# One-hot lanes in a PSUM bank and scatter sums added set by set, in a graph layer on one core

## The chip, the cores and the metric

The kernel runs on one core of one Trainium2 chip. The metric is the device time of one execution in microseconds (us); the median of three runs stands for the kernel.

## What is computed

A graph layer over 12500 nodes of 128 features and 400000 edges that are sorted by destination. The core of the reference, shortened:

```python
h = jnp.maximum(_layernorm(x, axis=-1), 0.0)
xs, xd = h[src], h[dst]
att = jax.nn.sigmoid(xs @ W_att[:d] + xd @ W_att[d:] + b_att)
messages = (xs @ W_msg + b_msg) * att
aggregated = jax.ops.segment_sum(messages, dst, num_segments=num_nodes)
gi = aggregated @ W_ih.T + b_ih
gh = h @ W_hh.T + b_hh
r = jax.nn.sigmoid(i_r + h_r)          # thirds of gi and gh
z = jax.nn.sigmoid(i_z + h_z)
n = jnp.tanh(i_n + r * h_n)
h_new = (1.0 - z) * n + z * h
return x + gamma * (h_new - mean) * rsqrt(var + BN_EPS) + beta
```

## The kernel before, in words

A first phase (to about 227 us) normalises the nodes and makes a table with one row per node: the message vector and the node's part of the score. It also sorts out the edge lists. The edges are then handled in two ways, side by side, in 53 units of 40 steps. Every engine has its own program, written out over the same units and steps; semaphores alone hold them together.

*Sparse part.* The nodes 0 to 5843 get their messages by gathering. Their first 1480 tiles of 128 edges are spread over the steps (`tile_at`), about 28 in a unit; 10 tiles are a group, 40 tiles a set. For a tile t, POOL gathers 128 table rows with an indirect DMA into a ring of ten (line 782), ACT makes the gates of the tile with a sigmoid over a window of 64 destinations (`gate`, line 906), DVE multiplies them by "is this edge's destination that lane" (`mask`, line 1193, which compares the constant `lane` in SBUF with `set_rel`), and PE sums the gated rows over the tile's edges (`scatter`, line 1450, a matrix product into 64 columns). Ten scatters of a group add up in PSUM. The groups alternate between banks 5 and 6. Then DVE adds the 64 columns to the aggregate in SBUF at an offset that it reads from a table (`add_group`, line 1201), three tiles after the group's last (`GROUP_LAG`).

*Dense part.* The last 52 blocks of 128 nodes get theirs by full matrices: for a pair of edge tables DVE makes one-hots in bf16, by comparing a constant lane pattern with each edge's key. `lo_hots` (line 1172) compares `lane_lo` with 8 pairs' source index within 128, 128x1024 elements; `key_hots` (line 1179) compares `lane_key`, 98 lanes x 2, with 16 keys, 128x1568 elements. There are 8 batches of both in a block, 416 in all, into two buffers each. PE multiplies the two one-hots (`build`, line 1460) into counts in banks 0 to 3. DVE multiplies the counts by the dense gates which ACT made ahead (`keep_pairs`, line 1209; `dense_gate`, line 910), and PE multiplies the outcome with the message table over 98 row tiles, spread over 36 steps of the next unit (`block_part`, line 1465, into bank 4). ACT may overwrite a part of a gate buffer when PE has done that part of the block matmuls (`block_parts`).

*GRU.* 98 jobs (52 dense blocks, 46 column tiles of the sparse aggregate) go through PE, ACT and DVE in up to three of five slots of a unit (`GRU_AT` and its followers). `gru_jobs` writes the order out before the program is built, from the count of groups that are added by a given step (`groups_before`). A gather job waits on PE for `groups_added`.

SP issues the loads of a set two sets ahead, once the scatters of a set are done, and the loads and stores of the GRU's tiles. After the units the batch statistics follow, and a last phase that normalises and writes the output, from about 2546 us.

Banks of PSUM in the units: 0 to 3 counts, 4 block sums, 5 and 6 scatter sums, 7 GRU.

Of the kernel before, what the change touches and what calls it, by code (L numbers as in the profile page):

```python
# [5 lines left out]
F32 = mybir.dt.float32  # L6
# [8 lines left out]
P = 128  # L15
# [20 lines left out]
PARTS = 36  # L36
PARTS_AT = 3
DENSE_AT = 7
GROUP_LAG = 3
GRU_AT = (2, 10, 18, 26, 33)  # L40
RZ_AT = (8, 16, 23, 32, 39)
U_AT = (10, 18, 25, 34, 40)
# [27 lines left out]

def groups_before(u, s):

    return GROUPS if u == BLOCKS and s > LAST_TILES + GROUP_LAG else max(0, tiles_before(u, s) - GROUP_LAG - 1) // GROUP


def groups_needed(j):
# [51 lines left out]
def gnn_program(nc, x, src, dst, W_msg, b_msg, W_att, b_att, W_ih, b_ih, W_hh, b_hh, gamma, beta, out):  # L128
# [51 lines left out]
    with ExitStack() as ctx:  # L180
# [6 lines left out]
        def sems(name, n):  # L187
            return [sem(f"{name}{i}") for i in range(n)]
# [128 lines left out]
        AM_BANK, SP_BANK, GRU_BANK = 4, 5, 7  # L317

        def ps_rows(b, j):
            return ps[:, 2 + 2 * b + j // 2, (j % 2) * 256:(j % 2) * 256 + WIDE]  # L320
# [5 lines left out]
        def ps_quad(q):  # L326

            return ps[:, 2 * (q % 2):2 * (q % 2) + 2, :].rearrange("p b (t k) -> p (b t) k", t=2)[:, :, 0:KEYS].rearrange(
                "p t (h w) -> p h t w", w=2)

        def turn_bank(e):

# [52 lines left out]
        set_loaded = sems("set_loaded", 2)  # L385
        keys_loaded = sems("keys_loaded", 2)
        score_loaded = sems("score_loaded", 2)
        gathered = sems("gathered", ROWS_RING)
        gates_ready = sem("gates_ready")
        masks_ready = sem("masks_ready")  # L390
# [77 lines left out]
        def keys_ready(engine, b):  # L468

            engine.wait_ge(keys_loaded[b % 2], 32 * (b // 2 + 1))  # L470
# [37 lines left out]
        def _(sp):  # L508
# [133 lines left out]
            for u in range(UNITS):  # L642
                if u and u + 1 < BLOCKS:
                    sp.wait_ge(pairs_built, u * (2 * BEATS))
                    load_keys(u + 1)
                if u + 2 < BLOCKS:
                    sp.wait_ge(gates_dense, u + 1)
                    load_score(u + 2)
                for s in range(STEPS_U):
                    t = tile_at(u, s)  # L650
                    if t is not None and t % SET == 0 and t and t // SET + 1 < SETS:
                        sp.wait_ge(tiles_summed, t)
                        load_set(t // SET + 1)
                    k = job_at(u, s, NEW_AT)
                    if k is not None:
                        after_new(k)
                    if u == BLOCKS - 1 and s == NEW_BACK_AT:
                        sp.wait_ge(block_parts, PARTS * (BLOCKS - 2) + free_part(BLOCKS - 2, D0 + (BLOCKS - 2) * P) + 1)
                        sp.dma_start(part(D0 + P, (BLOCKS - 3) * P), hn_dram[:, P:(BLOCKS - 2) * P]).then_inc(new_back, 16)
                    for c in x_parts(u - 1, s) if u >= BLOCKS - 1 else ():  # L660
                        sp.wait_ge(block_parts, PARTS * (u - 1) + s - PARTS_AT + 1)
                        load_x_again(c)
                    if u == BLOCKS and s == LAST_TILES + GROUP_LAG + 1:
                        sp.wait_ge(groups_added, GROUPS)
                        sp.dma_start(part(D0, P), hn_dram[:, 0:P]).then_inc(new_back, 16)

# [335 lines left out]
        def _(dve):  # L1002
# [167 lines left out]
            def lo_hots(b, batch):  # L1170
                first = batch * BATCH
                nc.vector.tensor_tensor(  # L1172
                    lo_hot[:, batch % 2, :, :, :], lane_lo[:, :, :].unsqueeze(1).broadcast_to((P, BATCH // 2, P, 2)),
                    set_lo[:, b % 2, first:first + BATCH].rearrange("p (j w) -> p j w", w=2).unsqueeze(2).broadcast_to(
                        (P, BATCH // 2, P, 2)), ALU.is_equal)

            def key_hots(b, batch):
                first = 2 * batch * BATCH
                nc.vector.tensor_tensor(  # L1179
                    key_hot[:, batch % 2, :, :, :],  # L1180
                    lane_key[:, :].rearrange("p (h w) -> p h w", w=2).unsqueeze(1).broadcast_to((P, BATCH, HI, 2)),
                    set_key[:, b % 2, first:first + 2 * BATCH].rearrange("p (j w) -> p j w", w=2).unsqueeze(2).broadcast_to(
                        (P, BATCH, HI, 2)), ALU.is_equal).then_inc(hots_ready, 1)

# [10 lines left out]

            def add_group(g, base):

                dve.wait_ge(tiles_summed, g * GROUP + GROUP)
                wait_reuse(dve, groups_added, g)
                window = agg[:, bass.ds(base, WIN)]  # L1200
                nc.vector.tensor_tensor(window, ps[:, SP_BANK + g % 2, 0:WIN], window, ALU.add).then_inc(groups_added, 1)

            def keep_pairs(b, q):

# [20 lines left out]
            def gru_new(k, w, new, entry):  # L1225
# [7 lines left out]
                dve.wait_ge(gru_line, k * 4 + 4)  # L1233
                nc.vector.bn_stats(bn_all[:, entry, :], new).then_inc(new_done, 1)

            keys_ready(dve, 0)
            lo_hots(0, 0)
            key_hots(0, 0)
            bases = {}
            for u in range(UNITS):  # L1240
                builds = u < BLOCKS
                for s in range(STEPS_U):
                    beat, i = s // PER_BEAT, s % PER_BEAT
                    t = tile_at(u, s)
                    if t is not None:
                        if t % SET == 0:
                            set_ready(dve, t // SET)
                            g = max(0, t // GROUP - 1)
                            bases = dict(enumerate(group_bases(g, GROUPS_S - (t == 0), ENGINE.DVE), g))
                        mask(t)  # L1250
                        if t % GROUP == GROUP_LAG and t > GROUP:
                            add_group(t // GROUP - 1, bases[t // GROUP - 1])
                    if u == BLOCKS and s == LAST_TILES + GROUP_LAG:
                        bases = dict(enumerate(group_bases(GROUPS - 1, 1, ENGINE.DVE), GROUPS - 1))
                        add_group(GROUPS - 1, bases[GROUPS - 1])
                    if s == 1 and u > 1:
                        keep_block(u - 2)
                    if i == 1 and beat and builds:
# [11 lines left out]
                            key_hots(b, batch)  # L1270
                    if i == 4 and builds:
                        keep_pairs(u, 2 * beat)
                    k = job_at(u, s, U_AT)
                    if k is not None:
                        gru_u(k, nodes_of(k)[1])
# [96 lines left out]
        def _(pe):  # L1372
# [72 lines left out]
            def scatter(t):  # L1445
                g = t // GROUP
                pe.wait_ge(masks_ready, t + 1)
                if t % GROUP == 0:
                    wait_reuse(pe, groups_added, g - 1)
                nc.tensor.matmul(ps[:, SP_BANK + g % 2, 0:WIN], row_ring[:, t % ROWS_RING, 0:D],  # L1450
                                 gate_ring[:, t % GATES_RING, :], start=t % GROUP == 0, stop=t % GROUP == GROUP - 1
                                 ).then_inc(tiles_summed, 1)

# [119 lines left out]
```

## Time and profile before

| | |
|---|---|
| median of 3 runs | 2604.01 us (2603.11 to 2608.52) |
| the profiled execution, its own time | 2602.26 us |
| its span in the profile | 2600.5 us |
| busy PE / DVE / ACT / POOL | 2193.2 / 2047.4 / 2023.9 / 1599.2 us |
| mean granted clock of TensorE | 0.939 |

The span is that of one execution as the hardware profiler took it; the time of the execution has 1.76 us more around it. A busy time counts an instruction from start to end; on DVE and PE the next one often starts before the one in front has ended, so busy times overlap. "Idle before" is put down to what was released last; "issue" is idle time for which the profile shows no releaser.

### The profile page before, as it was taken

How to read it: one execution, taken by the hardware profiler on the slowest of the kernel's cores; microseconds unless marked ns; L12 is line 12 of the kernel's file. 1: busy time of each engine (PE TensorE's matmuls, PEld its weight loads, DVE VectorE, ACT ScalarE, POOL GpSimd, SP SyncE). 2: the span in 40 equal slices, each digit the busy share in tenths (PEclk: the TensorE clock that was granted, in tenths of full speed). 3: DMA queues.
4: the chain of work that ended last, by engine and by line, in shares of the span. 5: the costliest groups of instructions: out<-in, count | busy, mean ns of one | idle time of the engine just before them, and what ended most of it. 6: DMA issues, size and time to landing. Idle time of an engine off the chain costs nothing.

```text
span 2600.5 us, 53903 instructions
## 1 busy us (share of the span) xinstructions
PE 2193.2 (84%) x18202; PEld 2064.2 (79%) x18202; DVE 2047.4 (79%) x4413; ACT 2023.9 (78%) x6980; POOL 1599.2 (61%) x1578
## 2 busy tenths in 40 slices
PE   3343889898989898999899998989999988989997
PEld 2333788888888888888888888888888888888887
DVE  3555888888888888888787878888888888888884
ACT  0229888888888888888888888888888888888853
POOL 4334666666666666666666666666666766666660
PEclk8665899999999999999999999999999999999999
DMA  5453222222222222222222222222222222222235
GB/s 143 132 167 89 49 55 51 55 52 52 54 53 53 54 54 52 53 53 55 51 54 52 56 53 53 54 53 53 53 54 53 53 52 53 52 56 51 52 116 191
DMA packets 167472, 171.57 MB, mean 66 GB/s; under 512 B 79461, under 2 KB 131735, under 8 KB 166943
## 3 DMA queue, kind: packets, MB, share of 16 engines
q0 software_dynamic: 49856, 102.96, 17.7%
q1 hardware_dynamic: 114564, 61.63, 9.1%
q10 hardware_dynamic: 2776, 3.52, 0.6%
q8 instruction: 147, 2.41, 0.4%
q14 instruction: 129, 1.06, 0.1%
HBM read 141.32 MB, written 26.65 MB: 65 GB/s over the span
## 4 chain that ended last, share of the span: by engine, by line
PE 56%; DVE 18%; ACT 15%; issue 8%; another core or an unknown queue 2%; DMA 0%; DVEq 0%; ACTq 0%
PE ps L1465 33%; ACT big L910 11%; PE ps L1450 10%; PE ps L1460 7%; DVE big L1209 6%; DVE gate_ring L1193 3%; ACT gate_ring L906 3%; DVE key_hot L1179 2%; PE ps L1471 2%; PE ps L1472 2%; DVE big L1138 1%; DVE lo_hot L1172 1%; PE ps L1473 1%; PE ps L1474 1%
## 5 line engine op out<-in xcount | busy, mean ns | idle before, releaser
L782 POOL DMA_INDIRECT row_ring<-node_table,set_idx x1480 | 1517.2, 1025 | 857.7 <-PE ps L1450 471.0
L910 ACT ACTIVATE big<-set_score,big 128x128 f32<-128x128 f32 x5096 | 1635.1, 389 | 342.8 <-PE ps L1465 291.8
L1465 PE MATMUL ps<-big 128*128 128x128 f32 x10192 | 1463.1, 283 | 8.9 <-issue 8.2
L1465 PEld LDWEIGHTS ps<-big 128*128 128x128 f32 x10192 | 1278.4, 194 | 12.3 <-issue 11.1
L1209 DVE TENSOR_TENSOR big<-ps,big 128x784 f32<-128x784 f32 x832 | 803.9, 966 | 37.0 <-remote 17.7
L1450 PE MATMUL ps<-gate_ring,row_ring 128*128 128x64 f32 x2960 | 572.8, 275 | 209.1 <-DVE gate_ring L1193 104.6
L1450 PEld LDWEIGHTS ps<-gate_ring,row_ring 128*128 128x128 f32 x2960 | 459.5, 195 | 310.0 <-DVE gate_ring L1193 157.7
L1193 DVE SCALAR_TENSOR_TENSOR gate_ring<-lane,set_rel,gate_ring 128x64 f32<-128x64 f32 x1480 | 417.4, 282 | 346.6 <-ACT gate_ring L906 231.2
L906 ACT ACTIVATE gate_ring<-set_win,row_ring 128x64 f32<-128x64 f32 x1480 | 484.6, 335 | 24.6 <-DMA row_ring<-node_table,set_idx 15.5
L1460 PE MATMUL ps<-key_hot,lo_hot 128*128 128x196 bf16 x3328 | 431.5, 252 | 27.5 <-DVE key_hot L1179 10.2
L1179 DVE TENSOR_TENSOR key_hot<-lane_key,set_key 128x1568 bf16<-128x1568 bf16 x416 | 402.7, 968 | 0.0
L1460 PEld LDWEIGHTS ps<-key_hot,lo_hot 128*128 128x128 bf16 x3328 | 314.8, 111 | 39.8 <-issue 36.5
L1172 DVE TENSOR_TENSOR lo_hot<-lane_lo,set_lo 128x1024 bf16<-128x1024 bf16 x416 | 284.8, 685 | 13.1 <-DMA set_key<-dense_key 13.1
L1421 PE MATMUL ps<-ident,big 128*128 128x128 f32 x98 | 22.8, 375 | 95.7 <-DVE big L1138 63.5
L1421 PEld LDWEIGHTS ps<-ident,big 128*128 128x128 f32 x98 | 14.9, 188 | 100.1 <-DVE big L1138 50.3
L1471 PE MATMUL ps<-h_blk,gates 128*128 128x128 f32 (+1 forms) x392 | 86.7, 307 | 0.5 <-DVE agg_blk L1215 0.5
L1471 PEld LDWEIGHTS ps<-h_blk,gates 128*128 128x128 f32 x392 | 67.9, 217 | 0.8 <-issue 0.6
L1149 DVE TENSOR_TENSOR big<-ps,big 128x260 f32<-128x260 f32 x48 | 18.2, 420 | 63.3 <-remote 50.5
L861 ACT ACTIVATE big<-ps 128x512 f32<-128x512 f32 (+1 forms) x25 | 14.7, 589 | 60.6 <-remote 32.1
L1430 PE MATMUL ps<-big 128*128 128x130 f32 x196 | 37.6, 355 | 24.2 <-ACT big L861 20.7
L773 POOL DMA_INDIRECT big<-in_src_dram,big x26 | 24.7, 949 | 50.9 <-DVE big L1057 43.5
L1430 PEld LDWEIGHTS ps<-big 128*128 128x128 f32 x196 | 35.1, 267 | 25.5 <-ACT big L861 21.5
(129 smaller groups left out, 970.7 us busy)
## 6 DMA issues: line engine op xcount, KB each, us to landing
row_ring<-node_table,set_idx POOLq DMA_INDIRECT x1480
big<-in_x_dram SPq DMA_DIRECT2D x48, 256.0 KB
h_blk<-hT_spill SPq DMA_DIRECT2D x97, 64.0 KB
node_table<-big SPq DMA_DIRECT2D x24, 258.0 KB
hT_spill<-big SPq DMA_DIRECT2D x24, 256.0 KB
out_dram<-big SPq DMA_DIRECT2D x24, 256.0 KB
set_win<-dst_scores SPq DMA_DIRECT2D x148, 32.0 KB
set_score<-dst_scores SPq DMA_DIRECT2D x52, 64.0 KB
```

The lines of the kernel that those rows point to most:

```text
L782: nc.gpsimd.indirect_dma_start(row_ring[:, t % ROWS_RING, :], None, table, bass.IndirectOffsetOnAxis(ap=set_idx[:, t // SET % 2, t % SET:t ...
L906: nc.scalar.activation(gate_ring[:, t % GATES_RING, :], set_win[:, t // SET % 2, t % SET // GROUP, :], ACT.Sigmoid, bias=row_ring[:, t % R ...
L910: return nc.scalar.activation(a_buf[b % 2][:, h, :], set_score[:, b % 2, :], ACT.Sigmoid, bias=m_all[:, h, D:ROW])
L1172: nc.vector.tensor_tensor(lo_hot[:, batch % 2, :, :, :], lane_lo[:, :, :].unsqueeze(1).broadcast_to((P, BATCH // 2, P, 2)), set_lo[:, b % ...
L1179: nc.vector.tensor_tensor(key_hot[:, batch % 2, :, :, :], lane_key[:, :].rearrange("p (h w) -> p h w", w=2).unsqueeze(1).broadcast_to((P, ...
L1193: nc.vector.scalar_tensor_tensor(out=hot, in0=lane[:, :], scalar=set_rel[:, t // SET % 2, t % SET:t % SET + 1], in1=hot, op0=ALU.is_equal, ...
L1209: nc.vector.tensor_tensor(a, ps_quad(q), a, ALU.mult).then_inc(pairs_kept, 1)
L1430: last = nc.tensor.matmul(ps_rows(r, j)[0:n, :], hbuf[:, r, j * P:j * P + n], w_table, start=True, stop=True)
L1450: nc.tensor.matmul(ps[:, SP_BANK + g % 2, 0:WIN], row_ring[:, t % ROWS_RING, 0:D], gate_ring[:, t % GATES_RING, :], start=t % GROUP == 0, ...
L1460: last = nc.tensor.matmul(ps_pairs(q, j), lo_hot[:, batch % 2, t // 2, :, t % 2], key_hot[:, batch % 2, t, :, :], start=True, stop=True)
L1465: return nc.tensor.matmul(ps[:, AM_BANK, 0:P], m_all[:, h, 0:D], a_buf[b % 2][:, h, :], start=h == 0, stop=h == HI - 1)
L1471: nc.tensor.matmul(both, gates[:, 3 + g, :], h, start=True, stop=False)
```

## The change

The second scatter bank, 6, becomes a bank of constants: before the units DVE copies the bf16 patterns `lane_lo` and `lane_key` into it as 128 and 98 words of 32 bits, and the 832 one-hot comparisons read their first input from there, as bf16. Their second input and their output stay in SBUF. The masks still compare `lane` in SBUF.

The four groups of a set now have 64 columns each of the one bank 5. They are added together, in the step of the next set's second tile, before its mask; the first add waits for the set's last scatter, and each add for the one before. PE doesn't scatter a set's first two tiles in their steps: it does tiles 0 and 1 in the step of tile 2, tiles 2 and 3 in that of tile 3, and goes on tile by tile; the first one waits until all four adds of the set before are done. The first set keeps its old steps. The offsets of a set's groups are loaded at the end of the step of its last tile. `groups_before` counts whole sets, so the slots of some GRU gather jobs change.

```diff
-GROUP_LAG = 3
+SET_LAG = 2
@@ groups_before
-    return GROUPS if u == BLOCKS and s > LAST_TILES + GROUP_LAG else max(0, tiles_before(u, s) - GROUP_LAG - 1) // GROUP
+    if u == BLOCKS and s > LAST_TILES + SET_LAG:
+        return GROUPS
+    return GROUPS_S * (max(0, tiles_before(u, s) - SET_LAG) // SET)
+
+def scattered_at(t):
+    k, i = t // SET, t % SET
+    if k == 0 or i > 3:
+        return (t,)
+    return ((), (), (t - 2, t - 1), (t - 1, t))[i]
@@ PSUM
+        def ps_window(g):
+            return ps[:, SP_BANK, (g % GROUPS_S) * WIN:(g % GROUPS_S + 1) * WIN]
+        ps_lane_lo = ps[:, LANE_BANK, 0:P]
+        ps_lane_key = ps[:, LANE_BANK, P:P + HI]
@@ sync
-                    if u == BLOCKS and s == LAST_TILES + GROUP_LAG + 1:
+                    if u == BLOCKS and s == LAST_TILES + SET_LAG + 1:
@@ vector: lo_hots, key_hots
-                    lo_hot[:, batch % 2, :, :, :], lane_lo[:, :, :].unsqueeze(1).broadcast_to((P, BATCH // 2, P, 2)),
+                    lo_hot[:, batch % 2, :, :, :], ps_lane_lo.bitcast(BF16).rearrange("p (l w) -> p l w", w=2).unsqueeze(1).broadcast_to(
+                        (P, BATCH // 2, P, 2)),
...
-                    lane_key[:, :].rearrange("p (h w) -> p h w", w=2).unsqueeze(1).broadcast_to((P, BATCH, HI, 2)),
+                    ps_lane_key.bitcast(BF16).rearrange("p (h w) -> p h w", w=2).unsqueeze(1).broadcast_to(
+                        (P, BATCH, HI, 2)),
@@ vector: add_group
-                dve.wait_ge(tiles_summed, g * GROUP + GROUP)
+                if g % GROUPS_S == 0:
+                    dve.wait_ge(tiles_summed, (g // GROUPS_S + 1) * SET)
                 wait_reuse(dve, groups_added, g)
                 window = agg[:, bass.ds(base, WIN)]
-                nc.vector.tensor_tensor(window, ps[:, SP_BANK + g % 2, 0:WIN], window, ALU.add).then_inc(groups_added, 1)
+                nc.vector.tensor_tensor(window, ps_window(g), window, ALU.add).then_inc(groups_added, 1)
@@ vector: before the units
+            dve.wait_ge(edges_kept, 11)
+            nc.vector.tensor_copy(ps_lane_lo, lane_lo[:, :, :].rearrange("p l w -> p (l w)").bitcast(F32))
+            nc.vector.tensor_copy(ps_lane_key, lane_key[:, :].bitcast(F32)).then_inc(lanes_kept, 1)
             keys_ready(dve, 0)
+            dve.wait_ge(lanes_kept, 1)
@@ vector: in the units
                         if t % SET == 0:
                             set_ready(dve, t // SET)
-                            g = max(0, t // GROUP - 1)
-                            bases = dict(enumerate(group_bases(g, GROUPS_S - (t == 0), ENGINE.DVE), g))
+                        if t % SET == SET_LAG - 1 and t > SET:
+                            add_set(t // SET - 1, bases)
                         mask(t)
-                        if t % GROUP == GROUP_LAG and t > GROUP:
-                            add_group(t // GROUP - 1, bases[t // GROUP - 1])
...
+                    if t is not None and t % SET == SET - 1:
+                        bases = set_bases(t // SET)
@@ tensor: scatter
-                if t % GROUP == 0:
-                    wait_reuse(pe, groups_added, g - 1)
-                nc.tensor.matmul(ps[:, SP_BANK + g % 2, 0:WIN], row_ring[:, t % ROWS_RING, 0:D],
+                if t % SET == 0:
+                    wait_reuse(pe, groups_added, g)
+                nc.tensor.matmul(ps_window(g), row_ring[:, t % ROWS_RING, 0:D],
@@ tensor: in the units
-                    if t is not None:
-                        scatter(t)
+                    for of in scattered_at(t) if t is not None else ():
+                        scatter(of)
```

## Rows read from the trace of the kernel before

**Rows 1.** The profile's page, busy time by engine and the chain that ended last.
```profile
PE 2193.2 (84%) x18202; PEld 2064.2 (79%) x18202; DVE 2047.4 (79%) x4413; ACT 2023.9 (78%) x6980; POOL 1599.2 (61%) x1578
...
PE 56%; DVE 18%; ACT 15%; issue 8%; another core or an unknown queue 2%; DMA 0%; DVEq 0%; ACTq 0%
```

**Rows 2.** Busy time by stretches: PE, PEld, DVE, ACT, POOL, then clock and DMA.
```profile
400.00:800.00 400.00, 361.62 (x3054) 341.25 (x3053) 329.09 (x679) 337.80 (x1187) 257.95 (x255) 0.97 0.24 53
```

**Rows 3.** Waits from 400 to 2400 us: who waited for whom, total us, times, longest.
```profile
POOL row_ring L782 <- PE ps L1450: 401.7, 407, 2.8
ACT big L910 <- PE ps L1465: 261.1, 222, 4.3
...
DVE gate_ring L1193 <- ACT gate_ring L906: 199.7, 287, 2.5
...
DVE gate_ring L1193 <- issue: 98.6, 198, 2.6
PE ps L1450 <- DVE gate_ring L1193: 81.7, 141, 2.2
PE ps L1450 <- issue: 74.1, 128, 2.6
```

**Rows 4.** Timeline at 1678 us: start, us, engine, line, what.
```profile
1677.99 0.33 ACT L906 ACTIVATE gate_ring<-set_win,row_ring 128x64 f32<-128x64 f32 x1
...
1678.35 0.28 DVE L1193 SCALAR_TENSOR_TENSOR gate_ring<-lane,set_rel,gate_ring 128x64 f32<-128x64 f32 x1 [0.22 <-issue]
...
1678.69 0.43 PE L1450 MATMUL ps<-gate_ring,row_ring 128*128 128x64 f32 x2
```

**Rows 5.** The ring of gathered rows: ns min/median/max, starts; and who waited for it.
```profile
L782 POOL DMA_INDIRECT row_ring<-node_table,set_idx x1480: 938/944/2302, 206.9 to 2543.4; - x185
...
  DMA row_ring<-node_table,set_idx: 15.5, 9
```

**Rows 6.** DVE's lines one by one: ns min/median/max, first and last start.
```profile
L1172 DVE TENSOR_TENSOR lo_hot<-lane_lo,set_lo x416: 675/684/739, 226.9 to 2529.2; 128x1024 bf16<-128x1024 bf16 x139
...
L1179 DVE TENSOR_TENSOR key_hot<-lane_key,set_key x416: 909/968/1027, 227.5 to 2530.0; 128x1568 bf16<-128x1568 bf16 x139
...
L1209 DVE TENSOR_TENSOR big<-ps,big x832: 911/967/976, 235.4 to 2541.1; 128x784 f32<-128x784 f32 x167
...
L1201 DVEq FUSED_REGOPS  x148: 46/46/46, 256.2 to 2549.3; - x148
L1201 DVE TENSOR_TENSOR big<-ps,big x148: 209/218/226, 256.3 to 2549.4; 128x64 f32 x148
```

**Rows 7.** Timeline at 1204 us, gathers on POOL beside a one-hot.
```profile
1204.67 0.69 DVE L1172 TENSOR_TENSOR lo_hot<-lane_lo,set_lo 128x1024 bf16<-128x1024 bf16 x1
...
1204.90 1.27 POOL L782 DMA_INDIRECT row_ring<-node_table,set_idx  x1 [1.02 <-PE ps L1450]
...
1209.13 0.94 POOL L782 DMA_INDIRECT row_ring<-node_table,set_idx  x1 [0.30 <-issue]
```

**Rows 8.** Groups by line: busy us, mean ns, then idle before.
```profile
L782 POOL DMA_INDIRECT row_ring<-node_table,set_idx x1480 | 1517.2, 1025 | 857.7 <-PE ps L1450 471.0 <-issue 298.2 <-remote 51.1
```

**Rows 9.** Timeline at 226 us, the first one-hot and the wait before it.
```profile
226.88 0.69 DVE L1172 TENSOR_TENSOR lo_hot<-lane_lo,set_lo 128x1024 bf16<-128x1024 bf16 x1 [13.09 <-DMA set_key<-dense_key]
```

**Rows 10.** DVE's timeline at 558 and 1684 us, dependent steps and an add.
```profile
558.84 0.28 DVE L1228 TENSOR_TENSOR h_blk<-h_blk,n_blk 128x128 f32<-128x128 f32 x1
559.16 0.29 DVE L1230 TENSOR_TENSOR h_blk<-z_blk,h_blk 128x128 f32<-128x128 f32 x1
...
1684.16 0.22 DVE L1201 TENSOR_TENSOR big<-ps,big 128x64 f32 x1
1684.29 0.96 DVE L1179 TENSOR_TENSOR key_hot<-lane_key,set_key 128x1568 bf16<-128x1568 bf16 x1
```

**Rows 11.** Timeline at 1202 us, first and last pair of a GRU job on PE.
```profile
1202.28 0.39 PE L1471 MATMUL ps<-h_blk,gates 128*128 128x128 f32 x2
...
1203.39 0.39 PE L1474 MATMUL ps<-big,gates 128*128 128x128 f32 x2
```

More of the change, by code:

```diff
@@ L316, in gnn_program @@
         ps = ctx.enter_context(nc.psum_tensor("ps", [P, 8, 512], F32))
-        AM_BANK, SP_BANK, GRU_BANK = 4, 5, 7
+        AM_BANK, SP_BANK, LANE_BANK, GRU_BANK = 4, 5, 6, 7
         def ps_rows(b, j):
@@ L387, in gnn_program @@
         score_loaded = sems("score_loaded", 2)
+        lanes_kept = sem("lanes_kept")
         gathered = sems("gathered", ROWS_RING)
@@ L1196, in add_group, with set_bases, add_set @@
             def add_group(g, base):
-                dve.wait_ge(tiles_summed, g * GROUP + GROUP)
+                if g % GROUPS_S == 0:
+                    dve.wait_ge(tiles_summed, (g // GROUPS_S + 1) * SET)
                 wait_reuse(dve, groups_added, g)
                 window = agg[:, bass.ds(base, WIN)]
-                nc.vector.tensor_tensor(window, ps[:, SP_BANK + g % 2, 0:WIN], window, ALU.add).then_inc(groups_added, 1)
+                nc.vector.tensor_tensor(window, ps_window(g), window, ALU.add).then_inc(groups_added, 1)
+            def set_bases(k):
+                return group_bases(k * GROUPS_S, GROUPS_S, ENGINE.DVE)
+            def add_set(k, bases):
+                for i, base in enumerate(bases):
+                    add_group(k * GROUPS_S + i, base)
             def keep_pairs(b, q):
@@ L1234, in gru_new @@
                 nc.vector.bn_stats(bn_all[:, entry, :], new).then_inc(new_done, 1)
+            dve.wait_ge(edges_kept, 11)
+            nc.vector.tensor_copy(ps_lane_lo, lane_lo[:, :, :].rearrange("p l w -> p (l w)").bitcast(F32))
+            nc.vector.tensor_copy(ps_lane_key, lane_key[:, :].bitcast(F32)).then_inc(lanes_kept, 1)
             keys_ready(dve, 0)
+            dve.wait_ge(lanes_kept, 1)
             lo_hots(0, 0)
             key_hots(0, 0)
-            bases = {}
+            bases = ()
             for u in range(UNITS):
@@ L1247, in _ @@
                             set_ready(dve, t // SET)
-                            g = max(0, t // GROUP - 1)
-                            bases = dict(enumerate(group_bases(g, GROUPS_S - (t == 0), ENGINE.DVE), g))
+                        if t % SET == SET_LAG - 1 and t > SET:
+                            add_set(t // SET - 1, bases)
                         mask(t)
-                        if t % GROUP == GROUP_LAG and t > GROUP:
-                            add_group(t // GROUP - 1, bases[t // GROUP - 1])
-                    if u == BLOCKS and s == LAST_TILES + GROUP_LAG:
-                        bases = dict(enumerate(group_bases(GROUPS - 1, 1, ENGINE.DVE), GROUPS - 1))
-                        add_group(GROUPS - 1, bases[GROUPS - 1])
+                    if u == BLOCKS and s == LAST_TILES + SET_LAG:
+                        add_set(SETS - 1, bases)
                     if s == 1 and u > 1:
```

## The prediction, made before the change was run

> **What bounds the kernel now.** I read the busy shares first [rows 1]: PE 84%, DVE 79%, ACT 78% of the span. No engine is full, so a share says little. The chain of what ended last passes through all three: PE 56%, DVE 18%, ACT 15%, and 8% "issue" [rows 1]. The table by stretches shows where the time lies: from 400 to 2400 us there are five stretches alike, of which the first stands in [rows 2]; in 400 us PE is busy 362, DVE 329, ACT 338, at a granted clock of 0.97. Nearly all that the change touches runs in this stage.
>
> The waits of that stage say how the three hang together [rows 3]. ACT idles before the dense gates, for PE's block matmuls to free a buffer (261.1 us). DVE idles before the masks, 199.7 us for ACT's gate and 98.6 us under "issue". PE idles before the scatters, 81.7 us for the mask and 74.1 us under "issue". So it is a ring: block matmuls free the buffer, ACT makes dense gates and then the next gate, DVE the mask, PE the scatter and more block matmuls. The stretch at 1678 us shows one turn [rows 4]: gate at 1677.99, mask at 1678.35, scatter at 1678.69, each as the one before ends. POOL waits 401.7 us for scatters to free its ring of rows [rows 3], and ACT's waits for a gathered row are 15.5 us in 9 over the whole span [rows 5]: POOL is ahead by its ring's length and off the path.
>
> **The one-hots from PSUM.** 416 lo_hots take 684 ns at the median, 416 key_hots 968 [rows 6]. The price of a column comes from two adds with an fp32 input in PSUM: 784 columns in 967 ns, 64 in 218 [rows 6]. The slope is (967 - 218) / 720 = 1.04 ns a column, the fixed part 218 - 64 x 1.04 = 151 ns. The one-hots go at half that slope: (684 - 151) / 1024 = 0.52 and (968 - 151) / 1568 = 0.52 ns an element, which I read as two bf16 elements at a time, each pair one 32-bit word.
>
> No row shows a bf16 read from PSUM, so I bound its cost. From above, one element at a time as the adds do: 1024 x 1.04 + 151 = 1216 ns and 1568 x 1.04 + 151 = 1782 ns, which is +532 and +814, 1.346 us a batch, x416 = 560 us of DVE work. From below, zero: the same fixed part of 151 ns fits the adds that read PSUM and the one-hots that don't, so PSUM has no start-up price here, and a gain has no room, since the one-hots are hardly stretched today (675 to 739 and 909 to 1027 ns [rows 6]). I take zero: the adds fetch a 32-bit word of PSUM every 1.04 ns, and a word holds a pair. The Trainium skill has a rule against the change: "VectorE: DVE Perf Modes", § "The perf-mode tier table (the rule you actually need)", puts a tensor_tensor with any PSUM operand at one element a cycle, by which the sum is the upper end, 560 us. The Trainium skill's "Vector Engine (DVE) Microarchitecture Reference", § "5.1 Performance modes — why throughput varies by op and dtype", asks for the paired mode only 16-bit operands at unit step, wherever they lie, by which the sum is zero. No row so far decides between the two.
>
> What the move may free is POOL: a gather that begins 0.23 us into a lo_hot takes 1.27 us, one clear of one-hots 0.94 [rows 7]. The median is 944 ns and the mean 1025 [rows 5, 8], so the stretching is 1480 x 81 ns = 120 us. If all of it goes, POOL waits 120 us longer for scatters on top of the 401.7, and nothing ends earlier: worth nothing here. If POOL had no lead, the prize would be the 15.5 us that ACT waits for rows.
>
> The two copies that fill the bank, 128 and 98 columns at about 0.3 us (as the 128-column operations in [rows 10]), stand in front of the wait for the first keys, where DVE idles 13.09 us [rows 9]. They cost nothing; without that wait, 0.6 us.
>
> **The adds set by set.** There are still 148, and still one load of bases per set. Today the instruction behind an add starts 0.13 us after it [rows 10], as they overlap. Four in a row wait for each other. The nearest rows are the GRU update's dependent steps, 0.32 us from start to start at a duration of 0.28 [rows 10], so 0.04 behind the end: an add would take 218 + 40 = 258 ns, and 304 if the register step of 46 ns ahead of each [rows 6] falls behind the wait too. A burst is 3 x 258 (or 304) + 130 = 0.90 to 1.04 us, against 4 x 0.13 = 0.52 spread over the set: 0.38 to 0.52 us more, 14 to 19 us over 37 sets.
>
> The burst stands ahead of the mask of a set's second tile; behind it on DVE are that mask, pair products and the next one-hots. PE needs that mask only with the third tile, and a tile comes every (2543.4 - 206.9) / 1480 = 1.58 us [rows 5], so the burst fits in front of PE's need. The later masks are up to 0.9 us late, less what DVE's idle time takes back: (199.7 + 98.6) us over 2000 / 1.58 = 1266 tiles is 0.24 us a tile. By the fourth tile, where PE asks for the newest mask again, 0.4 us may be left. So: 0 if idle time takes it all, 37 x 0.4 = 15 us if that remainder counts, 37 x 1.04 = 38 us if the burst falls on the path in full. I take 8, half of the middle case, since DVE mostly waits for ACT. The burst's new wait, for the set's last scatter, should be met when it is reached: a scatter begins 0.34 us behind its mask [rows 4], and this one lies two tiles back.
>
> **The scatters moved.** PE passes two tile steps without a mask and does two scatters in each of the next two. Its idle time before scatters is (81.7 + 74.1) / 1266 = 0.12 us a tile: two free tiles in 37 sets are 9 us, four are 18, and 0 if PE only waits later. I take 4. Holding back two scatters holds back two gathers by up to two tiles, 3.2 us; POOL makes one in 0.94 + 0.30 = 1.24 us [rows 7] against 1.58 a tile, and a ring of ten tiles lies ahead. Nothing, and a row that came late would be ACT's wait, then the mask's.
>
> **GRU jobs.** By the two versions of groups_before, 27 of the 46 gather jobs take a later slot; the last moves into unit 52. A job is 12 matmul passes, whose pairs start from 1202.28 to 1203.39 us, so 1.5 us of PE with the last pair [rows 11]. It is added there and taken from the unit before: 0 to +1.5 us, taken as 0. SP's load behind the last add comes one step earlier; nothing waits for it there.
>
> **Sum.** One-hots 0, POOL 0, adds +8, scatters -4, jobs 0: +4 us on the profiled execution's 2602.26, so 2606. That execution lies 1.75 us under the median of the runs, 2604.01, and I count 0.2%, about 5 us, as what a measurement of this kernel can tell from no change. The forecast is no change, 2606; its own range is 2597 to 2615.
>
> **Rivals.**
> 1. *DVE becomes the bound*: a PSUM operand takes the one-hots to one element at a time. The 416 batches lie between 226.9 and 2529.2 us [rows 6], where DVE idles 298.3 x 2302 / 2000 = 343 us by its waits at the masks. 560 us of work leave 217 with all of that used (2819) and 560 with none (3162); I take nine tenths used, 2602 + 251 = 2853. It decides from about 343 us, 0.82 us a batch. For it: every PSUM read here goes at one element a column. Against: all of them are fp32, one word each. By the Trainium skill's tier table, cited above, this is the case. Chance 0.15.
> 2. *The burst counts*: the late masks reach PE in every set and idle time doesn't take them back, because it falls at other tiles. +15 to +38 us with nothing won from the scatters, say 2622. For it: DVE holds 18% of the chain. Against: 287 waits of DVE for ACT in 2000 us. It decides from 0.14 us a set (5 us). Chance 0.23.
> 3. *The free steps count*: PE runs on for two tiles in each set, frees buffers sooner, and ACT's waits shrink; -9 to -18 us, say 2590. For it: ACT's 261.1 us hang on PE's block matmuls alone. Against: the fourth tile's mask ties PE to the ring again. Chance 0.20.
> 4. *POOL isn't freed*: the stretching comes from the masks, which keep two SBUF inputs, and gathers stay at 1025 ns. The time is my forecast's, for nothing hangs on it; it shares the forecast's 0.42.
>
> **Chances and range.** Forecast and rival 4 0.42, rival 1 0.15, rival 2 0.23, rival 3 0.20. Of rival 3 nearly all is faster and a little of the forecast too; of the forecast's own range the upper end is slower: faster 0.22, same 0.38, slower 0.40. Rival 1 left out leaves 0.15 out and little room besides: the range goes from all gains and no loss, 2602 - 18 = 2584, to the full burst with nothing won, 2602 + 38 = 2640.
>
> **What would show it.** Medians of lo_hot and key_hot within 20 ns of 684 and 968 are right, near 1216 and 1782 are rival 1. The mean gather near 950 ns, POOL's wait for scatters some 100 us longer and the span unmoved show POOL off the path. Adds should come in fours, 0.26 to 0.30 us apart. PE's idle time before scatters well under 156 us with ACT's wait for block matmuls smaller is rival 3; larger, with DVE's idle time less, rival 2. I am wrong in kind if the stage moves by more than 40 us while the one-hots keep their length.

## The result and the profile after

The changed kernel takes 2633.85 us at the median of six runs (2630.80 to 2638.94), the kernel before 2603.65 (2600.45 to 2608.52) beside it: a ratio of 1.0118 [1.0102, 1.0133], 30 us slower. That is inside the range (2584 to 2640) and outside the likeliest case, 2606 with its own range to 2615.

The page of the changed kernel, to be read against [rows 1]: busy time by engine, and the chain that ended last.
```profile
PE 2209.4 (84%) x18202; PEld 2087.6 (79%) x18202; DVE 2056.9 (78%) x4415; ACT 2023.2 (77%) x6980; POOL 1488.1 (57%) x1578
...
PE 56%; DVE 20%; ACT 13%; issue 7%; another core or an unknown queue 3%; DMA 0%; DVEq 0%; ACTq 0%
```
In a span 33 us longer, DVE and ACT are busy as long as before to 10 us, so for them the loss is waiting. POOL is busy 111 us less. PE, at the same 18202 matmuls, is busy 16 us longer and idle 16 us longer. The first stretch of the stage has the count of every engine down by a per cent or so (PE 3054 to 3014 instructions), against [rows 2]. The mean granted clock of the profiled execution is 0.933, that of before 0.939; but four executions of the change at 0.938 to 0.943 took 2630.80 to 2636.82 us, so the clock isn't the loss.

The same stretch of the table by stretches, after (PE, PEld, DVE, ACT, POOL, clock, DMA):
```profile
400.00:800.00 400.00, 358.00 (x3014) 340.52 (x3013) 326.67 (x674) 333.09 (x1169) 237.03 (x251) 0.96 0.24 52
```

The one-hots did not change. DVE's lines one by one, after, against [rows 6] (ns min/median/max, first and last start):
```profile
L1189 DVE TENSOR_TENSOR lo_hot<-ps,set_lo x416: 675/684/692, 226.3 to 2558.6; 128x1024 bf16<-128x1024 bf16 x139
...
L1197 DVE TENSOR_TENSOR key_hot<-ps,set_key x416: 909/966/971, 226.9 to 2559.4; 128x1568 bf16<-128x1568 bf16 x139
```
684 and 966 ns are the medians of before to 2 ns. The first and last start say where the 30 us went: the first lo_hot is 0.6 us earlier, the last 29.4 us later, so all of it lies in the units. Within a set, it lies at the start: from the second set to the last but one, counted from mask to mask, the first ten tiles of all sets together take 577.5 us for 551.0 before, the other thirty 1645.7 for 1647.2.

Gathers and adds as groups by line and form, after, against [rows 8] (busy us, mean ns, then idle before by releaser):
```profile
L799 POOL DMA_INDIRECT row_ring<-node_table,set_idx x1480 | 1405.8, 950 | 996.6 <-PE ps L1482 592.1 <-issue 312.2 <-remote 54.6
...
L1221 DVE TENSOR_TENSOR big<-ps,big 128x64 f32 x148 | 33.1, 224 | 27.8 <-remote 7.8 <-PE ps L1482 5.5
```
The mean gather fell from 1025 to 950 ns. The adds are 224 ns long, but now have 27.8 us of idle time in front of them.

DVE's timeline at 1569 us, after: the second tile's mask would follow the first's; four adds stand between (start, us; the adds are drawn as one line).
```profile
1569.32 0.29 DVE L1212 SCALAR_TENSOR_TENSOR gate_ring<-lane,set_rel,gate_ring 128x64 f32<-128x64 f32 x1 [2.52 <-ACT gate_ring L923]
1569.52 1.29 DVE L1221 TENSOR_TENSOR big<-ps,big 128x64 f32 x4
1570.73 0.30 DVE L1212 SCALAR_TENSOR_TENSOR gate_ring<-lane,set_rel,gate_ring 128x64 f32<-128x64 f32 x1
```
A burst is 1.29 us from its first start to its last end; three gaps from start to start and one add of 224 ns make that, so the gap is (1.29 - 0.224) / 3 = 0.355 us. Over all 37 bursts the median gap is 0.356 us.

Waits from 400 to 2400 us, after, against [rows 3]:
```profile
POOL row_ring L799 <- PE ps L1482: 499.2, 386, 4.5
ACT big L927 <- PE ps L1497: 285.3, 210, 4.5
...
DVE gate_ring L1212 <- ACT gate_ring L923: 184.2, 247, 2.9
...
PE ps L1482 <- DVE gate_ring L1212: 93.9, 155, 2.2
DVE gate_ring L1212 <- issue: 86.7, 189, 1.5
...
PE ps L1482 <- issue: 36.5, 69, 2.5
PE ps L1492 <- DVE big L1238: 27.5, 37, 3.4
...
PE ps L1492 <- issue: 11.5, 21, 1.9
```
The lines of L1492 belong to `build`, the pair products. Their counterparts before, not among the rows ahead of the prediction, and one more line that an experiment is read against:
```profile
DVE big L1209 <- remote: 13.5, 24, 2.5
...
PE ps L1460 <- DVE big L1209: 6.7, 15, 0.7
...
PE ps L1460 <- issue: 5.5, 12, 0.7
```
PE's wait before scatters fell by 25 us (81.7 + 74.1 = 155.8 to 93.9 + 36.5 = 130.4), and its wait before pair products rose by 27 (12.2 to 39.0), where the line named is DVE's `keep_pairs`. What the free steps won, PE gave back at pair products. ACT's wait for the block matmuls grew by 24 us, from 261.1, but not in every run that loses time, as the experiments show. POOL waits 97 us longer for scatters and nothing ends earlier for it.

### The profile page after: what moved, and what is told of

Read it like the earlier page. It is cut to its first block, busy times and chain, and to the rows that moved or that the text cites. A ratio compares the mean times of both kernels' runs of the same rounds, so it can differ in the third digit from the quotient of the medians.

```text
span 2633.2 us, 53721 instructions
## 1 busy us (share of the span) xinstructions
PE 2209.4 (84%) x18202; PEld 2087.6 (79%) x18202; DVE 2056.9 (78%) x4415; ACT 2023.2 (77%) x6980; POOL 1488.1 (57%) x1578
## 4 chain that ended last, share of the span: by engine, by line
PE 56%; DVE 20%; ACT 13%; issue 7%; another core or an unknown queue 3%; DMA 0%; DVEq 0%; ACTq 0%
PE ps L1497 33%; ACT big L927 10%; PE ps L1482 9%; PE ps L1492 8%; DVE big L1238 7%; DVE gate_ring L1212 3%; ACT gate_ring L923 2%; DVE key_hot L1197 2%; PE ps L1503 2%; PE ps L1504 2%; DVE big L1155 1%; PE ps L1505 1%; DVE lo_hot L1189 1%; PE ps L1506 1%
## 5 line engine op out<-in xcount | busy, mean ns | idle before, releaser
L799 POOL DMA_INDIRECT row_ring<-node_table,set_idx x1480 | 1405.8, 950 | 996.6 <-PE ps L1482 592.1
L1482 PE MATMUL ps<-gate_ring,row_ring 128*128 128x64 f32 x2960 | 559.5, 275 | 188.1 <-DVE gate_ring L1212 115.0
L923 ACT ACTIVATE gate_ring<-set_win,row_ring 128x64 f32<-128x64 f32 x1480 | 484.3, 334 | 27.2 <-DMA row_ring<-node_table,set_idx 16.7
L1492 PE MATMUL ps<-key_hot,lo_hot 128*128 128x196 bf16 x3328 | 433.8, 253 | 57.7 <-DVE big L1238 32.3
L1197 DVE TENSOR_TENSOR key_hot<-ps,set_key 128x1568 bf16<-128x1568 bf16 x416 | 401.8, 966 | 0.0
L1492 PEld LDWEIGHTS ps<-key_hot,lo_hot 128*128 128x128 bf16 x3328 | 313.7, 110 | 75.7 <-issue 72.4
L1189 DVE TENSOR_TENSOR lo_hot<-ps,set_lo 128x1024 bf16<-128x1024 bf16 x416 | 284.2, 683 | 11.8 <-DMA set_key<-dense_key 11.8
L1462 PE MATMUL ps<-big 128*128 128x130 f32 x196 | 37.2, 352 | 30.3 <-ACT big L878 27.4
L1504 PE MATMUL ps<-agg_blk,gates 128*128 128x128 f32 x208 | 55.4, 361 | 0.0
```

Of the source, the lines that this page charges most:

```text
L799: nc.gpsimd.indirect_dma_start(row_ring[:, t % ROWS_RING, :], None, table, bass.IndirectOffsetOnAxis(ap=set_idx[:, t // SET % 2, t % SET:t ...
L923: nc.scalar.activation(gate_ring[:, t % GATES_RING, :], set_win[:, t // SET % 2, t % SET // GROUP, :], ACT.Sigmoid, bias=row_ring[:, t % R ...
L1189: nc.vector.tensor_tensor(lo_hot[:, batch % 2, :, :, :], ps_lane_lo.bitcast(BF16).rearrange("p (l w) -> p l w", w=2).unsqueeze(1).broadcas ...
L1197: nc.vector.tensor_tensor(key_hot[:, batch % 2, :, :, :], ps_lane_key.bitcast(BF16).rearrange("p (h w) -> p h w", w=2).unsqueeze(1).broadc ...
L1482: nc.tensor.matmul(ps_window(g), row_ring[:, t % ROWS_RING, 0:D], gate_ring[:, t % GATES_RING, :], start=t % GROUP == 0, stop=t % GROUP == ...
L1492: last = nc.tensor.matmul(ps_pairs(q, j), lo_hot[:, batch % 2, t // 2, :, t % 2], key_hot[:, batch % 2, t, :, :], start=True, stop=True)
```

## Experiments

Three theories stood at the start. T1: the burst of adds counts. T2: the held-back scatters cost, either because the freed steps leave PE idle and the doubled ones are late (2a) or because the rings behind them run out (2b). T3: the lanes in PSUM cost. The kernels ran in three groups on three chips, on which the kernel before took 2601.40, 2561.49 and 2566.15 us; across groups only ratios to the kernel before on the same chip are compared. No trace of the kernel before was taken on the second and third chip; waits there are read against another run of the same chip where there is one.

**The first one-hot input back in SBUF** (against the change), run on two of the chips.
```diff
-  ps_lane_lo.bitcast(BF16) ... (P, BATCH // 2, P, 2)
+  lane_lo[:, :, :].unsqueeze(1).broadcast_to((P, BATCH // 2, P, 2))
-  ps_lane_key.bitcast(BF16) ... (P, BATCH, HI, 2)
+  lane_key[:, :].rearrange("p (h w) -> p h w", w=2).unsqueeze(1).broadcast_to((P, BATCH, HI, 2))
```


> The changed kernel with the one-hots' first input back in SBUF; everything else as changed. Theory 1 (the burst of four dependent adds on DVE, 1.29 us, takes the 30 us): the lanes cost nothing, so 2630 to 2638. Theory 2 (the held-back scatters take them, by the rings of rows and gates): the same, 2630 to 2638. Theory 3 (the PSUM lanes take them, by some contention that the one-hots' own length does not show): 2600 to 2608. By all three the mean gather goes back from 950 to about 1025 ns.

> The changed kernel with the one-hots' first input in SBUF, once more, beside the run above. If the PSUM lanes cost some 6 us: 1.008 to 1.0105, clear of the run above. If they cost nothing and the first difference was chance: 1.011 to 1.013, as above.

Measured: 1.0095 [1.0078, 1.0111], 2627.12 us, and 1.0100 [1.0078, 1.0122], 2589.27 us. So most of the loss, some 25 us of 30, has nothing to do with where the lanes lie. In the first run PE waits 37.2 us at pair products, nearly as in the change; ACT waits 243.5 us for the block matmuls, less than before the change:
```profile
ACT big L927 <- PE ps L1495: 243.5, 208, 5.1
...
PE ps L1490 <- DVE big L1236: 21.9, 33, 3.2
...
PE ps L1490 <- issue: 15.3, 21, 2.3
```
The mean gather went back to 1031 and 1038 ns. The row of the second run (busy us, mean ns, idle):
```profile
L799 POOL DMA_INDIRECT row_ring<-node_table,set_idx x1480 | 1535.8, 1038 | 818.8 <-PE ps L1480 429.8 <-issue 313.3 <-remote 38.5
```

**The change itself again**, on the second and third chip, for a ratio there.

> The changed kernel once more, on the chip of the three below, to set it against the run with the lanes in SBUF (ratio 1.0095 to the kernel before, interval 1.0078 to 1.0111). If the PSUM lanes cost nothing: 1.008 to 1.011, as that run. If they cost some 6 us: 1.011 to 1.013, as the changed kernel showed at first (1.0118).

> The changed kernel, on the same chip as the next run, to part the lanes from the rest: 1.011 to 1.013 (it gave 1.0118 and 1.0122).

Measured: 1.0122 [1.0100, 1.0145], 2592.58 us, and 1.0125 [1.0101, 1.0149], 2597.78 us. Three results of the change lie at 1.0118 to 1.0125, two without the lanes at 1.0095 and 1.0100. The difference, 0.0024 or about 6 us, has the same sign each time, and the intervals overlap: it isn't settled that the lanes cost anything, and with one-hots of the same length no row shows how they would.

**Held-back scatters alone** (against the kernel before: alternating banks, adds as they were).
```diff
+def scattered_at(t): ...          # as in the change
-                    if t is not None:
-                        scatter(t)
+                    for of in scattered_at(t) if t is not None else ():
+                        scatter(of)
```


> The kernel before with the scatters of a set's first two tiles held back as in the change; lanes in SBUF, adds group by group, two banks. Theory 1: no loss, rather the gain that the free steps may bring, 2588 to 2606. Theory 2: all or most of the loss, 2622 to 2636. Theory 3: 2600 to 2608.

Measured: 1.0058 [1.0041, 1.0075], 2617.17 us, 15.8 us slower. This is the step for which the prediction had a gain of 4. Busy time, and its waits from 400 to 2400 us:
```profile
PE 2210.5 (84%) x18202; PEld 2082.7 (79%) x18202; DVE 2044.6 (78%) x4413; ACT 2024.5 (77%) x6980; POOL 1602.3 (61%) x1578
```
```profile
ACT big L918 <- PE ps L1473: 284.4, 218, 4.6
...
PE ps L1458 <- DVE gate_ring L1201: 85.0, 151, 3.3
PE ps L1458 <- issue: 59.6, 101, 1.9
...
PE ps L1468 <- DVE big L1217: 15.2, 28, 2.2
PE ps L1468 <- issue: 12.3, 22, 1.5
```
PE's pattern in the change is here without its adds or its lanes: less wait before scatters (144.6 for 155.8) and more before pair products (27.5 for 12.2). From the second set to the last but one, PE's wait at pair products in the steps of a set's tiles 0 to 2 is 14.4 us, for 1.2 before and 28.8 in the change: it belongs to the held steps. But the two places together are only 4 us, and PE's busy time is 17 us longer than the 2193.2 of before. The granted clock of this execution is 0.935 for 0.939, which may be a part of that; the four executions of this run lie at 0.935 to 0.942, the nine of the kernel before at 0.931 to 0.943, so the clock doesn't explain the median. The waits shown don't add up to the 15.8 us.

**The set-by-set adds alone** (against the change: sets alternate between banks 5 and 6, no scatter is held back, lanes in SBUF).
```diff
-            return ps[:, SP_BANK, (g % GROUPS_S) * WIN:...]
+            return ps[:, SP_BANK + g // GROUPS_S % 2, (g % GROUPS_S) * WIN:...]
-                    wait_reuse(pe, groups_added, g)
+                    wait_reuse(pe, groups_added, g - GROUPS_S)
-                    for of in scattered_at(t) if t is not None else ():
-                        scatter(of)
+                    if t is not None:
+                        scatter(t)
```


> The adds set by set as in the change, but sets alternate between banks 5 and 6, so no scatter is held back and PE never waits for the adds of the set just done; lanes in SBUF. Theory 1: the burst alone, 2622 to 2640. Theory 2: no loss, 2600 to 2608. Theory 3: 2600 to 2608.

Measured: 1.0034 [1.0013, 1.0055], 2611.01 us, 9.6 us slower. PE's wait for DVE at pair products, 8.8 us, is close to the 6.7 of before; ACT's for the block matmuls is 270.3:
```profile
ACT big L925 <- PE ps L1489: 270.3, 228, 4.9
...
PE ps L1484 <- DVE big L1234: 8.8, 18, 0.8
```
So the pair products' waits go with the held-back scatters and not with the burst. The two parts add up: 15.8 + 9.6 = 25.4 us, and both together (lanes in SBUF) took 25.7 on the same chip. None of these three times lies in a range that was expected of it: each theory had put the whole loss down to one cause.

**The burst made twice as long** (against the change: four more dependent adds, into a scratch tile, ahead of the real ones; extra work, nothing left out).
```diff
+            dve.wait_ge(tiles_summed, (k + 1) * SET)
+            for i in range(GROUPS_S):
+                wait_reuse(dve, burned, k * GROUPS_S + i + 1)
+                nc.vector.tensor_tensor(burn[:, :], ps_window(k * GROUPS_S + i), burn[:, :], ALU.add).then_inc(burned, 1)
+            dve.wait_ge(burned, (k + 1) * GROUPS_S + 1)
...               # `burn` in SBUF, cleared before the units, and the semaphore `burned`
```


> The changed kernel with four more dependent adds of the same shape, into a scratch tile that nothing reads, ahead of the four real ones: the burst grows from 1.29 to about 2.7 us, 37 times 1.4 us = 52 us of DVE. Theory 1: most of it passes through to the time, 2665 to 2690. Theory 2: the burst is hidden as the first one is, 2634 to 2645; theory 3 the same.

Measured: 1.0250 [1.0233, 1.0267], 2665.41 us. Against the change's 1.0118 that is 0.0132, 34 us. DVE's timeline at 1580 us, and the two groups of adds by line:
```profile
1580.82 1.00 DVE L1234 TENSOR_TENSOR burn<-ps,burn 128x64 f32<-128x64 f32 x4 [2.40 <-remote]
1581.95 1.29 DVE L1223 TENSOR_TENSOR big<-ps,big 128x64 f32 x4
```
```profile
L1223 DVE TENSOR_TENSOR big<-ps,big 128x64 f32 x148 | 33.3, 225 | 20.0 <-DVE big L1223 0.7 <-issue 0.3
L1234 DVE TENSOR_TENSOR burn<-ps,burn 128x64 f32<-128x64 f32 x148 | 32.9, 222 | 19.1 <-remote 9.0 <-PE ps L1490 6.1
```
The scratch adds put the real ones 1.13 us later, 42 us over 37 sets, and not the 52 expected. So about four fifths of an added microsecond reaches the end. A part of the 34 us may be the clock: the four executions lie at 0.924 to 0.931, those of the change at 0.928 to 0.943. The scratch adds, of the same shape and each waiting for the one before, start (1.00 - 0.224) / 3 = 0.259 us apart, and the real ones 0.356. What the real ones have and the scratch ones haven't is a window whose offset is read through a register. The wait for the last scatter has moved to the scratch adds (9.0 and 6.1 us).

**The adds in the order 0, 2, 1, 3** (against the change: the second and the fourth wait for no add just in front of them; the GRU's waits for groups are rounded up to whole sets, and the last set keeps its order).
```diff
-            for i in range(GROUPS_S):
-                add_group(g + i, bases[i])
+            for i, n in ((0, 0), (2, 0), (1, 2), (3, 2)) if k < SETS - 1 else ((0, 0), (1, 1), (2, 2), (3, 3)):
+                add_group(g + i, bases[i], g + n)
```


> The changed kernel with the four adds in the order 0, 2, 1, 3, of which the second and the fourth wait for nothing, as windows two groups apart share no column (the last set keeps the old order); the burst falls from 1.29 to about 0.86 us. If the burst's length passes to the time as the doubled burst's did (35 of 52 us): 37 x 0.43 x 0.67 = 11 us less, 1.0075 to 1.009. If only a burst longer than the present one counts: 1.011 to 1.013.

Measured: 1.0088 [1.0068, 1.0109], 2586.65 us, against 1.0125 for the change on the same chip. DVE's timeline at 1544 us, and the group by line:
```profile
1544.30 0.28 DVE L1212 SCALAR_TENSOR_TENSOR gate_ring<-lane,set_rel,gate_ring 128x64 f32<-128x64 f32 x1 [1.81 <-ACT gate_ring L923]
1544.50 0.84 DVE L1221 TENSOR_TENSOR big<-ps,big 128x64 f32 x4
1545.34 0.28 DVE L1212 SCALAR_TENSOR_TENSOR gate_ring<-lane,set_rel,gate_ring 128x64 f32<-128x64 f32 x1
```
```profile
L1221 DVE TENSOR_TENSOR big<-ps,big 128x64 f32 x148 | 26.3, 218 | 13.3 <-remote 5.6 <-PE ps L1483 2.5
```
The burst is 0.84 us for 1.29, 16.7 us less over 37 sets, and 0.0037, 9.5 us, came back: a little over half, where the run with the doubled burst passed on four fifths. That is T1 from the other side, at the edge of what the intervals part.

**Held-back scatters with longer rings** (against the run with held-back scatters alone).
```diff
-ROWS_RING = 10
+ROWS_RING = 14
-GATES_RING = 8
+GATES_RING = 12
```


> The run that only holds back scatters (ratio 1.0058), with a ring of 14 gathered rows in place of 10 and of 12 gates in place of 8. Theory 2a (two scatters a set, 0.22 us each, leave steps in which PE now waits at the next pair product, and add to steps in which it has no idle time; 37 x 0.44 = 16 us): unchanged, 1.004 to 1.008. Theory 2b (the held-back scatters keep gathers and gates from starting): the loss goes, 0.998 to 1.002.

Measured: 1.0048 [1.0029, 1.0068], 2573.08 us; the same loss as with short rings (1.0058) within the intervals. The waits at the pair products stay near those of the short rings, 13.1 us for 15.2 on PE:
```profile
ACT big L918 <- PE ps L1473: 238.0, 201, 4.3
...
PE ps L1468 <- DVE big L1217: 13.1, 20, 2.2
...
PE ps L1468 <- issue: 10.0, 20, 1.5
```
So 2b falls.

**Only the first tile held back**, done with the second (against the run with held-back scatters alone).
```diff
-    if k == 0 or i > 3:
+    if k == 0 or i > 1:
         return (t,)
-    return ((), (), (t - 2, t - 1), (t - 1, t))[i]
+    return ((), (t - 1, t))[i]
```


> The same run with only the first tile of a set held back, done with the second. Theory 2a: half the loss, 8 us, 1.002 to 1.004. Theory 2b: the rings have two tiles to spare in most sets, so the loss is nearly gone, below 1.0015. If any break of the one-by-one order costs a fixed amount: 1.004 to 1.007.

Measured: 0.9998 [0.9984, 1.0013], 2560.38 us. One tile held back costs nothing. Its waits:
```profile
ACT big L918 <- PE ps L1473: 261.8, 189, 4.3
...
PE ps L1468 <- issue: 8.7, 16, 1.0
...
PE ps L1468 <- DVE big L1217: 6.6, 14, 0.9
```
On the same chip, PE's wait at pair products is 23.1 us with two tiles held and long rings and 15.3 with one. ACT's wait for the block matmuls is 261.8 here, without a loss, and 238.0 there, with one: it is no sign of the loss. If each held tile cost its own work, one would have cost about half of 15. It is the second that costs, so 2a as a sum over tiles isn't borne out. The value lies where 2b was expected (below 1.0015), but the longer rings speak against 2b; neither form of the theory told both runs.

**The change with one tile held back** (against the change: the burst stands ahead of the first tile's mask).
```diff
-SET_LAG = 2
+SET_LAG = 1
...
-    if k == 0 or i > 3:
+    if k == 0 or i > 1:
         return (t,)
-    return ((), (), (t - 2, t - 1), (t - 1, t))[i]
+    return ((), (t - 1, t))[i]
...
-                        if t % SET == SET_LAG - 1 and t > SET:
+                        if t % SET == SET_LAG - 1 and t >= SET:
```

> The changed kernel with its burst one tile earlier, ahead of the mask of a set's first tile, so that PE holds back one scatter a set and does it with the second. If the second held tile is what costs 15 us (two held gave 1.0058, one held 0.9998) and the burst and the lanes keep theirs: 1.004 to 1.008. If the burst costs it all whenever PE waits for the adds, or if its wait for the last scatter is now met late: 1.010 to 1.016.

Measured: 1.0113 [1.0089, 1.0136], 2595.81 us, the second of the expected cases and not the smaller loss. The adds' group by line, from the slowest of its four executions (2606.34 us), says why they are no better placed:
```profile
L1221 DVE TENSOR_TENSOR big<-ps,big 128x64 f32 x148 | 33.2, 224 | 58.1 <-issue 16.8 <-PE ps L1482 15.0 <-remote 11.3
```
DVE idles 58.1 us before the adds, for 27.8 in the change: one tile earlier, the burst more often finds the set's last scatter not yet done. One held tile fewer on PE is paid for by more waiting on DVE. This run has both in one edit and doesn't tell their sizes apart.

**Gates one tile ahead** (against the kernel before: ACT makes the gate of tile t + 1 in the step of tile t; a test of the prediction's ring).
```diff
-                    if t is not None and t >= GATES_EARLY:
-                        gate(t)
+                    if t is not None and GATES_EARLY <= t + 1 < SPARSE:
+                        gate(t + 1)
```


> The kernel before with ACT making the gate of tile t + 1 in the step of tile t, so that the mask finds its gate ready; nothing of the change is in it. If the ring of ACT's gate, DVE's mask and PE's scatter is what sets the pace of the stage, as the prediction read it, DVE's waits for gates (200 us of 2000) shrink and the time falls, 2520 to 2590. If PE's own work sets it and the waits only fill what is left, nothing moves, 2596 to 2606.

Measured: 0.9987 [0.9970, 1.0003], 2558.88 us: no change that can be told. Its waits from 400 to 2400 us:
```profile
ACT big L910 <- PE ps L1465: 218.4, 190, 4.6
...
DVE gate_ring L1193 <- ACT gate_ring L906: 91.0, 139, 2.4
...
DVE big L1209 <- remote: 60.9, 69, 3.0
...
DVE gate_ring L1193 <- issue: 47.9, 83, 2.0
```
DVE's wait for gates halved, 298.3 to 138.9 us, and its wait at `keep_pairs` went from 13.5 to 60.9; on the same chip, the run with one tile held back has 283.0 and 11.0. The gate's lateness was not what set the pace: with half of that wait gone, DVE waits elsewhere. The ten executions have a granted clock of 0.928 to 0.935, the kernel before on this chip 0.934 to 0.948. So a gain of a few us may have been lost to the clock: the kernel before, 2561.49 at the median, took 2562.41 to 2565.74 us in its four executions at 0.934 and 0.935. No version that was run is faster than the kernel before by more than its interval.

## Why the prediction was right or wrong

*The one-hots from PSUM: right.* Zero was taken out of 0 to 560 us, and 684 and 966 ns say zero. Rival 1 falls. The rule of the Trainium skill, "VectorE: DVE Perf Modes", § "The perf-mode tier table (the rule you actually need)", one element a cycle for a tensor_tensor with any PSUM operand, differs from this trace: at one element a column the lo_hot would take 1216 ns, by the prediction's estimate, and it took 684. The measurement decides. The Trainium skill's "Vector Engine (DVE) Microarchitecture Reference", § "5.1 Performance modes — why throughput varies by op and dtype", agrees: 16-bit operands at unit step suffice. A loss of about 6 us beside the lanes, seen twice, is left open.

*POOL freed but worth nothing: right.* Gathers lost 75 ns in the mean of the 81 forecast, POOL's busy time 111 us of 120, and its wait for scatters took up 97. Rival 4 falls with its condition: the masks' two SBUF inputs did not keep the gathers long, and with the one-hots' lanes back in SBUF the stretching came back too. In the trace of before, gathers that overlap a one-hot average 1103 ns and the others 953; in that of the change, gathers that overlap a mask average 948 and the others 954. The Trainium skill, "SBUF — State Buffer", § "Who interferes with whom", has the same condition, that a DVE instruction with two SBUF inputs contends with a GpSimd instruction that reads SBUF, and for the one-hots the two means, 950 and 1038 ns, agree. For the masks, whose two inputs lie in SBUF too, the 948 and 954 ns do not; there the measurement decides.

*The adds set by set: the term came out near, 9.6 us for 8, but two of its parts were off.* The burst was to be 0.90 to 1.04 us and is 1.29: the starts lie 0.356 us apart and not 0.258 to 0.304. I had taken the gap behind a finished add from the GRU's steps, 0.04 us, plus 0.046 for the register step; it is 0.356 - 0.224 = 0.132 us. The first part was right, as the scratch adds show with 0.259 us from start to start; the window read through a register was mis-sized, at some 0.10 us and not 0.046. Against the 0.52 of single adds that is 0.77 us a set, 28 us, of which a third reached the end when the adds were changed alone. And the new wait for the last scatter, called met, is not always met: of 27.8 us before the adds, 7.8 are under remote and 5.5 under PE, 13.3 us or 0.36 us a set.

*The scatters moved: this is the step that failed.* It was taken at -4 with bounds of -18 and 0, "0 if PE only waits later". It had no loss end, and it measured +15.8 us. Half of the step was seen: PE's wait before scatters did fall, by 25 us in the change and 11 with held-back scatters alone. But PE then waits at its pair products, whose line names DVE's emptying of the counts' banks: 12.2 us before, 27.5 with held-back scatters alone, 39.0 in the change. Every run that holds back two tiles has 23 us or more there, and the runs with the adds alone and with one tile alone 12.4 and 15.3 (26.6 where one tile is held behind the burst). I read this as PE coming to the pair product earlier than DVE empties the banks; no run took that wait away, so this cause is argued and not shown. It isn't the whole of the loss either, as the waits of the run with held-back scatters alone come to 4 us of 15.8. ACT's wait for the block matmuls, a sign that the prediction named, doesn't go with the loss: it is 285.3 us in the change and 243.5 with the lanes in SBUF. Why one held tile costs nothing and two cost 15 us stays open. PE's busy time, 16 us longer in the changed kernel, may be in part the clock of the profiled execution: on the other two chips the change has 2197.1 us at 0.933 and 2187.1 at 0.940.

*Rings of rows and GRU jobs at nothing:* longer rings did not help, as said. The jobs' slots weren't tried alone; they are inside the run of the adds alone, so its 9.6 us are not the burst's for certain.

*The sum and the cases.* "No change" was wrong. Rival 2 has the place, 2622 with up to 2640, and its sign; but it is named after the burst, which alone gives 9.6 us. The 30 us are the adds (9.6), the held-back scatters (15.8) and some 6 beside the lanes, which the intervals leave open. That the time still lies inside the range is luck: the upper end was 38 us for a burst in full, and a loss for which the sum had no term took the room that the burst left. Rival 3 has its sign in one row, PE's wait before scatters, and not in the other, ACT's wait, nor in the time. The prediction's reading of the bound, one ring through ACT's gate, was too narrow as well: gates a tile ahead halve DVE's wait for them and the time stays within the interval.

## What to carry to other kernels

A step that an engine may skip is no gain until the next thing it waits for is named: look up whose buffer it asks for next, and give a moved step a loss end as well as a gain end. Small operations that were single and overlapped cost their full dependent gap when they are put in a row where each waits for the one before; take them out of each other's way, as the order 0, 2, 1, 3 did. Price an unknown operand place from both ends, by the rows that read it and at no cost, and then look at the duration, which settles it in one row. Look for a wait that seems to explain a loss in every run that has the loss: ACT's grew in two of them and shrank in others.

## What the runs showed of the hardware

- A bf16 comparison with one input in PSUM and one in SBUF goes at the rate of two SBUF inputs: 684 ns for 1024 elements a partition, 966 for 1568.
- Four adds of 64 columns, into windows whose offset is read through a register, start 0.356 us apart at 0.224 us each when each waits for the one before; into a fixed tile, 0.259 us. Where the second and the fourth wait for nothing just ahead of them, the four take 0.84 us and not 1.29.
- Indirect gathers on POOL average 950 ns beside one-hots with one SBUF input, and 1025 (before), 1031 and 1038 beside those with two. Masks of 64 columns with two SBUF inputs don't lengthen them (948 ns beside one, 954 clear of any).
- The kernel before took 2601.40 us on one chip and 2561.49 and 2566.15 on two others, 1.5% apart, while the ratio of the change stayed at 1.0118 to 1.0125.
